# Causal mask of S by bf16 products on TensorE, with ones-products and expert pieces in new places

## The diff under test

The mask of S is no longer added by VectorE. Four bf16 products for each diagonal block and head, each over 32 rows, 128 columns wide, add it in PSUM on TensorE: the left factor holds ones at the rows 4r + j, the right one -1e30 right of the diagonal of that row. The two factors come from a constant that GpSimd's queue loads into `prob` and VectorE turns into bf16 once. The places of some other work move too: the ones-products of key tiles 1 and 3 go behind T0 and those of tile 2 behind S1; gate and up are cut into eight pieces (chunk k, gate or up) instead of four chunks and spread as 3, 3, 2 (5 and 3 for the first pair of a sequence); in the first round the rows of the next pair are turned before v of tile 2 is projected, and v of tile 3 is projected before T0. ScalarE's order follows.

```diff
-        mask = sb("mask", [P, 2 * P])
+        causal_parts = sb("causal_parts", [P, 2, 4, P], BF16)
...
-            nc.gpsimd.dma_start(mask[:], d["mask"]).then_inc(added, FIRST)
+            nc.gpsimd.dma_start(prob[:, 0, 0:2 * 4 * P], d["causal_parts"]).then_inc(added, FIRST)
...
@@ ScalarE, sequence
                 expert_out(0)
+                expert_rows(i, 1)
                 value(2)
                 act.wait_ge(added, FIRST + 16 * ADDS * i)
                 for g in range(NG + 1):
...
                         if g == 1:
-                            expert_tanh(i, g)
+                            value(3)
                         exps(g - 1, 0)
-                        if g == 1:
-                            value(3)
                         if pair:
                             expert_turned(i, g)
                     if 0 < g < NG:
                         expert_out(g)
-                    if g < NG and (g + 1 < PAIRS or more):
+                    if 0 < g < NG and (g + 1 < PAIRS or more):
                         expert_rows(i, g + 1)
                     if g:
                         exps(g - 1, 1)
                         exps(g - 1, 2)
-                        if g < NG and (g + 1 < PAIRS or more):
-                            expert_tanh(i, g + 1)
+                    if g < NG and (g + 1 < PAIRS or more):
+                        expert_tanh(i, g + 1)
@@ VectorE, peaks
                     dve.wait_ge(*full(i, "s", g, fill, GH - 1))
-                    own = len(S_FILLS[fill])
-                    first = S_FILLS[fill][0] * P
-                    diagonal = ring[:, :, first:first + own * P]
-                    nc.vector.tensor_tensor(diagonal, diagonal,
-                                            mask[:, 0:own * P].unsqueeze(1).to_broadcast([P, GH, own * P]), ALU.add)\
-                        .then_inc(masked_s, 1)
-                    dve.wait_ge(masked_s, START + FILLS * (NG * i + g) + fill + 1)
                     for t, col, width in s_blocks(fill):
                         nc.vector.tensor_reduce(peak[:, t], ring[:, :, col:col + width], AX_X, ALU.max)\
                             .then_inc(s_read, 1)
...
                     dve.wait_ge(added, FIRST)
+                    nc.vector.tensor_copy(causal_parts[:].rearrange("p a j n -> p (a j n)"), prob[:, 0, 0:2 * 4 * P])\
+                        .then_inc(const_set, 1)
                     expert_gate(0, 0)
@@ TensorE, expert_gate_up
-            def expert_gate_up(i, g, chunks=range(KC)):
-                if chunks[0] == 0:
+            GATE_UP = [(k, w) for k in range(KC) for w in range(2)]
+
+            def expert_gate_up(i, g, parts=GATE_UP):
+                if parts[0] == (0, 0):
...
@@ TensorE, scores
                         for a, c in ((0, 0), (0, 1), (1, 0)):
                             for h, b in enumerate(banks):
                                 d = slice(HD * h, HD * (h + 1))
-                                last = nc.tensor.matmul(b[:, col:col + width], turned[a][d, 0, g, t * P:(t + 1) * P],
-                                                        turned[c][d, 1, g, 0:width], start=(a + c == 0), stop=(a == 1))
+                                nc.tensor.matmul(b[:, col:col + width], turned[a][d, 0, g, t * P:(t + 1) * P],
+                                                 turned[c][d, 1, g, 0:width], start=(a + c == 0), stop=False,
+                                                 skip_group_check=True)
+                        for j in range(4):
+                            for h, b in enumerate(banks):
+                                d = slice(HD * h, HD * (h + 1))
+                                last = nc.tensor.matmul(b[:, col + width - P:col + width], causal_parts[d, 0, j],
+                                                        causal_parts[d, 1, j], start=False, stop=(j == 3),
+                                                        skip_group_check=True)
                     last.then_inc(ring_full, 1)
@@ TensorE, heads and sums
-                    pe.wait_ge(masked, START + NT * (NG * i + g) + {0: 1, 1: 3, 2: 4}[tiles[-1] if tiles[-1] != 3 else 1])
+                    pe.wait_ge(masked, START + NT * (NG * i + g) + {0: 1, 1: 3, 3: 3, 2: 4}[tiles[-1]])
...
                     if tiles[0] == 0:
+                        pe.wait_ge(v_ready, START + NT * (i + 1))
@@ TensorE, the loop over the groups
                     if g < NG:
                         scores(g, 0)
                     if g == 0:
+                        expert_rows(i, 1)
                         project_v(2)
                     else:
                         shifts(g - 1)
                         if g >= 2:
                             values(g - 2, (0, 1, 3))
-                            sums(g - 2, (0, 1, 3))
+                            sums(g - 2, (0,))
                         else:
-                            expert_gate_up(i, 1, range(3, KC))
+                            project_v(3)
                         scores_t(g - 1, 0)
-                        if g == 1:
-                            project_v(3)
-                        else:
+                        if g >= 2:
+                            sums(g - 2, (1, 3))
                             values(g - 2, (2,))
-                            sums(g - 2, (2,))
                         if pair:
                             expert_turn(i, g)
                     if g < NG:
                         scores(g, 1)
+                        if g >= 2:
+                            sums(g - 2, (2,))
                         if g:
                             expert_down(g)
-                    if next_pair:
+                    elif g >= 2:
+                        sums(g - 2, (2,))
+                    if g and next_pair:
                         expert_rows(i, g + 1)
                     if g:
                         scores_t(g - 1, 1)
                     if next_pair:
-                        expert_gate_up(i, g + 1, range(2))
+                        expert_gate_up(i, g + 1, GATE_UP[:3] if g else GATE_UP[:5])
...
                     if g < NG:
                         scores(g, 2)
                     if next_pair:
-                        expert_gate_up(i, g + 1, range(2, 3))
+                        expert_gate_up(i, g + 1, GATE_UP[3:6] if g else GATE_UP[5:])
                     if g:
                         scores_t(g - 1, 2)
                         if next_pair:
-                            expert_gate_up(i, g + 1, range(3, KC))
+                            expert_gate_up(i, g + 1, GATE_UP[6:])
```

More of the change, by code:

```diff
@@ L651, in stage_two @@
         x_full, v_full, wo_full = count("x_full"), count("v_full"), count("wo_full")
-        masked_s, s_read, shift_hi, shift_lo = count("masked_s"), count("s_read"), count("shift_hi"), count("shift_lo")
+        s_read, shift_hi, shift_lo = count("s_read"), count("shift_hi"), count("shift_lo")
         shift_full, shift_in = count("shift_full"), count("shift_in")
@@ L1143, in expert_rows @@
                 last.then_inc(xeT_full, 1)
-            def expert_gate_up(i, g, chunks=range(KC)):
-                if chunks[0] == 0:
+            GATE_UP = [(k, w) for k in range(KC) for w in range(2)]
+            def expert_gate_up(i, g, parts=GATE_UP):
+                if parts[0] == (0, 0):
                     pe.wait_ge(xeT_ready, START + PAIRS * i + g + 1)
                     pe.wait_ge(ye_ready, START + PAIRS * i + g)
[L1149 to L1156, removed]
+                for k, w in parts:
+                    if w == 0 or (k, w) == parts[0]:
+                        pe.wait_ge(gu_in[k], START + 32 * (PAIRS * i + g + 1))
+                    for ab in range(2):
+                        last = nc.tensor.matmul((ea, eb)[w][ab * CAP:(ab + 1) * CAP, 0:I],
+                                                xeT[:, k, ab * CAP:(ab + 1) * CAP], wgu[:, w, ab, k],
+                                                start=(k == 0), stop=(k == KC - 1), skip_group_check=True)
+                    if w:
+                        last.then_inc(gu_full, 1)
             def expert_turn(i, g):
@@ L1323, in sequence @@
                     expert_down(0)
-                    pe.wait_ge(const_set, 1)
+                    pe.wait_ge(const_set, 2)
                 for g in range(NG + 1):
@@ L1414, in _constants @@
     c["sin"] = np.ascontiguousarray((np.sin(emb).astype(np.float32) * sign).reshape(NT, P, HD).transpose(1, 0, 2))
-    c["mask"] = np.tile(np.where(p[None, :] <= p[:, None], 0.0, -1e30).astype(np.float32), (1, 2))
+    row = np.arange(P)[:, None, None] % HD * 4 + np.arange(4)[None, :, None]
+    col = np.arange(P)[None, None, :]
+    parts = np.stack([np.where(col == row, 1.0, 0.0), np.where(col > row, -1e30, 0.0)], axis=1)
+    c["causal_parts"] = np.ascontiguousarray(parts.reshape(P, 2 * 4 * P).astype(np.float32))
     return c
```

## The computation

```python
xn = _layernorm(x, axis=-1)
# attention on xn, q and k rotated
scores = jnp.einsum('bhqd,bhkd->bhqk', q, k) / math.sqrt(HD)
causal = jnp.triu(jnp.ones((S, S), bool), k=1)
scores = jnp.where(causal, -jnp.inf, scores)
attn = jax.nn.softmax(scores, axis=-1)
out = jnp.einsum('bhqk,bhkd->bhqd', attn, v)
...
# experts on the tokens gathered for each of them
g = jax.nn.silu(jnp.einsum('ech,ehi->eci', x_ec, w_gate))
u = jnp.einsum('ech,ehi->eci', x_ec, w_up)
y = jnp.einsum('eci,eih->ech', g * u, w_down)
...
x = x + attention(xn) + experts(xn)
```

## Baseline

| | before |
|---|---|
| median of 3 runs | 1448.88 us (1447.02 to 1448.9) |
| the profiled execution, its own time | 1449.2 us |
| span in the profile | 1447.4 us |
| TensorE busy | 1326.4 us (92%) |
| VectorE busy | 872.1 us (60%) |
| ScalarE busy | 408.2 us (28%) |
| GpSimd busy | 381.8 us (26%) |
| granted TensorE clock, mean | 0.987 of full speed |

### Its profile

How to read it: one execution, slowest core, us unless ns; L and a number is a source line. 1 busy time by engine, 2 the same in 40 slices (tenths; PEclk the granted TensorE clock), 3 DMA queues, 4 the chain that set the end, 5 groups by cost and what they waited for, 6 DMA issues and landing times.

```text
span 1447.4 us, 24855 instructions
## 1 busy us (share of the span) xinstructions
PE 1326.4 (92%) x10584; PEld 862.5 (60%) x10584; DVE 872.1 (60%) x1405; ACT 408.2 (28%) x549; POOL 381.8 (26%) x448
## 2 busy tenths in 40 slices
PE   5999999798999999989998999999999999999975
PEld 5888888574447545754574457445744674466433
DVE  4878788554546555656465646564747475647452
ACT  2222122112332233223322332233233223332331
POOL 0366555531320132022202220231123112211221
PEclk9999999899999999999999999999999999999988
DMA  6233333157826472656266616761676166822611
GB/s 198 88 117 118 132 104 116 48 161 248 274 66 190 147 246 59 189 182 215 56 189 212 218 23 190 236 201 20 187 244 194 49 169 231 276 76 65 220 36 29
DMA packets 141566, 217.91 MB, mean 151 GB/s; under 512 B 21184, under 2 KB 88256, under 8 KB 141424
## 3 DMA queue, kind: packets, MB, share of 16 engines
q1 hardware_dynamic: 125344, 190.71, 38.0%
q0 software_dynamic: 16112, 25.61, 10.0%
HBM read 182.59 MB, written 33.98 MB: 150 GB/s over the span
## 4 chain that ended last, share of the span: by engine, by line
PE 54%; DVE 16%; ACT 6%; issue 1%; POOL 1%; DMA 1%; ACTq 0%; DVEq 0%; SPq 0%; POOLq 0%
PE ring L1271 12%; DVE peak L1064 9%; PE ring L1203 6%; PE ring L1188 6%; ACT prob L930 5%; PE ea L1153 5%; DVE ring L1059 4%; PE sum_bank L1228 4%; PE o_bank L1228 4%; PE eb L1153 4%; PE ring L1305 3%; PE o_bank L55 3%; PE ring L1174 2%; DVE t L1082 2%; PE eb L1259 2%; PE ring L1207 2%
## 5 line engine op out<-in xcount | busy, mean ns | idle before, releaser
L1059 DVE TENSOR_TENSOR ring<-ring,mask 128x512 f32<-128x512 f32 (+1 forms) x96 | 84.2, 877 | 257.2 <-PE ring L1188 257.2
L930 ACT ACTIVATE prob<-ring 128x2048 f32<-128x2048 f32 (+1 forms) x96 | 153.0, 1594 | 260.1 <-PE ring L1207 260.1
L1064 DVE TENSOR_REDUCE peak<-ring 128x4 f32<-128x2048 f32 (+3 forms) x128 | 187.8, 1488 | 3.3
L867 POOL TENSOR_SCALAR_AFFINE_SELECT prob<-prob 128x512 f32<-128x512 f32 x128 | 79.6, 633 | 414.1 <-ACT prob L930 414.1
L1082 DVE RECIPROCAL t<-sum_bank 128x256 f32<-128x256 f32 x64 | 109.9, 1738 | 86.6 <-PE sum_bank L1228 86.6
L76 POOL DMA_INDIRECT slots<-entry,row_u x128 | 139.7, 1091 | 37.4 <-issue 37.4
L1271 PE MATMUL ring<-w_h,xT_h 128*128 128x512 f32 x288 | 119.7, 416 | 8.1 <-SPq L784 8.1
L1153 PE MATMUL ea<-wgu,xeT 128*64 128x384 f32 x512 | 109.1, 505 | 6.7 <-ACT xeT L900 6.7
L857 POOL DMA_INDIRECT out_rows<-ye,now_s x64 | 92.5, 1446 | 84.7 <-DMA out_rows<-ye,now_s 74.4
L1271 PE MATMUL ring<-w_h,xT_l 128*128 128x512 f32 x288 | 114.1, 396 | 0.0
L1271 PE MATMUL ring<-w_l,xT_h 128*128 128x512 f32 x288 | 113.0, 392 | 0.0
(11 more groups left out here) (189 smaller groups left out, 2622.3 us busy)
## 6 DMA issues: line engine op xcount, KB each, us to landing
wgu<-in_w_gate SPq DMA_DIRECT2D x128, 384.0 KB, 5.1
wgu<-in_w_up SPq DMA_DIRECT2D x128, 384.0 KB, 6.5
wdn<-in_w_down SPq DMA_DIRECT2D x64, 768.0 KB, 6.1
x_in<-in_x SPq DMA_DIRECT2D x8, 1024.0 KB, 5.8
xn_rows<-xn SPq DMA_DIRECT2D x8, 1024.0 KB
out_rows<-y_out SPq DMA_DIRECT2D x32, 256.0 KB, 2.2
out_rows<-prob POOLq DMA_DIRECT2D x8, 1024.0 KB, 13.7
x_rows<-xn_rows SPq DMA_DIRECT2D x7, 1024.0 KB, 5.9
```

Source lines behind the costliest of these rows:

```text
L930: nc.scalar.activation(prob[:, :, to:to + width], ring[:, :, 0:width], ACT.Exp, scale=SCALE)\
L1059: nc.vector.tensor_tensor(diagonal, diagonal, mask[:, 0:own * P].unsqueeze(1).to_broadcast([P, GH, own * P]), ALU.add)\
L1064: nc.vector.tensor_reduce(peak[:, t], ring[:, :, col:col + width], AX_X, ALU.max)\
```

## On the chip

The kernel now needs 1.1% less time.

The changed kernel takes 1431.78 us (median of 4 runs, 1429.35 to 1436.39), the kernel before in the same runs 1448.89 us: a ratio of 0.9888, 95% interval 0.986 to 0.9916, so 17.1 us less. The profiled execution took 1430.57 us with a span of 1428.8 us, against a span of 1447.4 us before: 18.6 us less.

A forecast was written before the change was run, and what follows sets the result against it. It took TensorE, nearly always busy in the attention loop, as the bound, with only 67.9 us of waits to win. -59 + 11 + 28 = -20 us and a little more gave 1424 us, between 1404 and 1443 us 8 times in 10.

The forecast's parts named there:

- 59 us off: TensorE's waits in the attention loop: of 67.9 us for maxima, exponentials and expert rows, 59 us were to go.
- 11 us of a new wait: Second round of each sequence, before S1: TensorE waits some 1.4 us for the exponential, 11 us over eight sequences.
- 28 us added: Mask products on TensorE's path: 512 quads, starting some 0.055 us apart if bf16 goes as fast as float32r, 28 us.
- 43.3 us of waits for VectorE's maxima: TensorE's waits for VectorE's row maxima in the attention loop, 36.4 + 6.9 us: nearly all to go.
- 6.7 us for the turned expert rows: TensorE's wait in the attention loop for the turned expert rows, 6.7 us: nearly all to go.
- 17.9 us for the exponentials: TensorE's waits for ScalarE's exponentials in the attention loop, 10.0 + 7.9 us: half to go.
- 5 us for work cut in pieces: A little more off than the 20 us sum, where work that was cut in pieces fits better, giving 1424 us.
- The rival, quads of 0.15 us: bf16 mask quads on TensorE start 0.15 us apart: 77 us added against 48 won, about 1478 us; slower: chance 0.08.

## Looking back

### Why the prediction was right, and what the gain is made of

The main cause of the measured outcome: the change takes 48.7 us of waiting from TensorE (67.9 to 19.2 us) and puts 29.8 us of busy time onto it (1326.4 to 1356.2 us), nearly all of it mask products, and the span falls by the difference, 18.6 us (1447.4 to 1428.8 us). The prediction had 59 us off, 11 us of a new wait and 28 us added, so 20 us less, which is 1429 us; it then took off 5 us more, to 1424 us, for work that would fit better when cut in pieces. The median came out at 1431.78 us, 17.1 us less.

In the points, S is the pass of the scores whose row maxima VectorE takes and T the pass whose exponentials ScalarE takes; each fills the four banks three times a group, S0 to S2 and T0 to T2. A round is one pass through the loop over a sequence's groups.

- Nearly all of the 43.3 us of waits for VectorE's maxima were to go. They fell to 1.3 us. Right.
- The 6.7 us for the turned expert rows were to go. They fell to 0.7 us. Right, and the new places do it: they alone left 0.7 us, the mask products alone 6.7 us.
- Half of the 17.9 us for the exponentials was to go, and 11 us of a new wait to come before S1 in the second round of each sequence. The new wait is there, 1.5 us in each of the eight sequences just where v of tile 3 (the values' projection for the last key tile) used to stand, 12 us; of the old waits 5 us are left. Together 17.2 us where the prediction had 20. Right.
- The 5 us for work cut in pieces had no row behind it, and nothing of it shows: with the new places and no mask in S at all TensorE's busy time was 1326.6 us (granted clock 0.984), before it was 1326.4 us (0.987).
- The mask products were sized at 0.055 us for a quad of four, 28 us. With the products alone left out of the changed kernel, span and TensorE's busy time both fell by 29.6 us, 0.058 us for a quad (32 to 33 us between executions at the same granted clock). The rival, quads of 0.15 us, did not occur.

That last size was right by luck. The prediction took it from float32r quads in the kernel before, as three starts 801.97, 802.03 and 802.08. The third of these is the start of a weight load; the products that belong to it start later:

```profile
802.14 0.29 PE L1188 MATMUL ring<-turned_h,turned_l 32*128 32x128 f32 x4
```

So the three quads start 0.06 and 0.11 us apart, 0.085 us on the average, and 512 at that pace are an estimated 43.5 us. The same sum would then have given -59 + 11 + 43.5 = -4.5 us, some 1444 us. The bf16 quads went at 0.05 us each (four in 0.20 us), faster than those they were priced by, and that made up for the misreading.

What the prediction didn't weigh is which half of the change earns the gain. It credited the shorter turn of VectorE and the new places together, and did not ask what either takes alone. They remove the same waits.

- With the new places alone, and VectorE's mask kept, the kernel took 1412.2 us: 35 us less than the kernel before in the same runs, and 20 us less than the whole change. TensorE's waits for the maxima were 8.4 us.
- With the mask products alone, in the old places, it took 1438.35 us, 9 us less than the kernel before in the same runs: the waits for the maxima fell to 4.8 us, and 27 us of busy time came in.

Either half takes most of the 43.3 us. Once the new places are there, VectorE's mask runs while TensorE has other work, and taking it off VectorE saves 7 us of waits more for some 30 us of products on TensorE. So the exchange of engines is worth 9 us in the old order and costs 20 us in the new one (22 to 24 us between executions at the same granted clock); the whole gain of the change is that of the new places, less what the mask products give back.

The Trainium skill, Perfetto Trace Analysis, Optimization Strategies, says that when the matmul engine idles waiting for others one should "optimize those engines that are blocking the critical path". In the old order the runs agree (VectorE's mask left out, with nothing in its place: 1409.95 us against 1447.59 us); here putting other work into the wait did nearly the same (1412.2 us) and took no work away from VectorE.

Which of the moved pieces covers how much was not run apart. The trace of the kernel before shows where T's 36.4 us of waits for the maxima stood: 8 waits of 1.18 us before T0 in the second round, 23 of some 0.41 us before T1, 23 of some 0.63 us before T2, and two, of 1.0 and 2.1 us, at the end of the last sequence. The pieces put ahead of these places are v of tile 3 (T0), the ones-products of tile 2 (T1) and more of gate and up (T2). With them, and VectorE's mask kept, T waits 5.5 us in 10 places. For T1 that run holds its own comparison: in the later rounds, behind the ones-products, it starts without the 0.41 us of idle time, 0.13 us after VectorE's last maximum in the round read; in the second round, where no ones-products are due yet, it still waits 0.41 us in six of the eight sequences.

### What to carry to other kernels

Before work is moved from an engine with slack onto the one that is 92% busy, look at what stands between the producer's last instruction and the consumer's first: if other work of the busy engine can be moved into that gap, the wait goes at no cost, while work moved onto the busy engine costs its full time. Two cures for the same wait don't add up; run each alone, and also with the disputed work left out, which gives the floor for both. And account for a span as busy time plus named waits: here the rest stayed within 2 us over six kernels, so the two terms could be trusted. Compare executions at the same granted clock where the difference is only a few microseconds.

### What the runs showed of the hardware

Products of 32 rows and 128 columns, four at a time on the four 32-row strips and each with its own weight load, go about twice as fast in bf16 as in float32r here. In the changed kernel four bf16 quads start from 770.39 us on and give way to the next product at 770.59, 0.05 us each; the three float32r quads behind them take from 770.59 to 770.96, 0.12 us each. Over its whole trace the median from one bf16 quad to the next is 0.056 us, and from the second float32r quad of 128 columns in a row to the third 0.11 us. Over the span a mask quad costs 0.058 us, or up to 0.065 us at the same granted clock.

The weight loads differ by the same factor, 93 ns at the median against 181 to 184 ns; that it is they that set the pace was not tested. These lines are of the weight loads of the changed kernel, the bf16 factors over the whole run and a float32r factor in a window of 34 us (duration ns min/median/max):

```profile
L1191 PEld LDWEIGHTS ring<-causal_parts x2048: 90/93/147, 334.2 to 1379.4; 32*128 32x128 bf16 x187
```

```profile
L1185 PEld LDWEIGHTS ring<-turned_h x28: 181/181/186, 769.8 to 799.5; 32*128 32x128 f32 x28
```

The Trainium skill, TensorE: Matmul & The Clock Gate, The mechanism, says that weight loads and matmuls on different 32-row strips overlap. The trace agrees: a mask product lasts 214 ns at the median and its weight load 93 ns, and sixteen of each start and give way to the next product within 0.20 us.

The time of one kernel follows the granted clock: the kernel with the new places and no mask in S had spans of 1394.8 and 1394.6 us at a mean of 0.986 of full speed, 1399.2 us at 0.984 and 1401.5 us at 0.981.
